# Moving small VectorE and GpSimd jobs between the units of an attention pipeline: expert choice, reciprocals, token scales, row sums

**Profiler page.** How to read it: one execution, slowest core, us unless ns; L and a number is a source line. 1 busy time by engine, 2 the same in 40 slices (tenths; PEclk the granted TensorE clock), 3 DMA queues, 4 the chain that set the end, 5 groups by cost and what they waited for, 6 DMA issues and landing times. The chain is left out here.

```text
span 316.4 us, 6251 instructions
## 1 busy us (share of the span) xinstructions
PE 256.6 (81%) x1914; PEld 148.5 (47%) x1914; DVE 185.9 (59%) x523; ACT 148.0 (47%) x352; POOL 161.1 (51%) x341
## 2 busy tenths in 40 slices
PE   2839867769799988978799989888897657899892
PEld 2414346522444544544344444544444323698792
DVE  2754905539357496686664397495773644475461
ACT  1021112321635858948714766956759620344330
POOL 8369604220523624836713843836557652176574
PEclk9999985785569999999955799999999776999998
DMA  7920040021001101012011001102000061423220
GB/s 254 386 91 1 0 113 8 12 65 40 19 0 35 36 14 43 16 33 68 3 33 37 34 10 42 54 25 58 20 4 34 20 249 36 115 88 87 86 65 20
DMA packets 19169, 18.60 MB, mean 59 GB/s; under 512 B 2737, under 2 KB 16561, under 8 KB 19009
## 3 DMA queue, kind: packets, MB, share of 16 engines
q1 hardware_dynamic: 15744, 10.22, 11.5%
q10 hardware_dynamic: 2016, 4.83, 4.2%
q0 software_dynamic: 1376, 3.16, 2.9%
HBM read 8.77 MB, written 5.34 MB: 45 GB/s over the span
## 5 line engine op out<-in xcount | busy, mean ns | idle before, releaser
L652 POOL TENSOR_SCALAR_AFFINE_SELECT arena<-arena 128x256 f32<-128x256 f32 x128 | 50.4, 420 | 79.2 <-ACT arena L526 79.1
L1210 DVE TENSOR_REDUCE mx<-PS 128x4 f32<-128x1024 f32 (+1 forms) x48 | 58.3, 1215 | 35.3 <-PE PS L835 34.8
L526 ACT ACTIVATE arena<-PS 128x768 f32<-128x768 f32 x64 | 51.5, 808 | 34.7 <-PE PS L800 34.0
L814 PE MATMUL PS<-arena,vst 128*64 128x256 f32 (+1 forms) x512 | 60.9, 364 | 4.7 <-POOL arena L652 4.7
L814 PEld LDWEIGHTS PS<-arena,vst 128*64 128x64 f32 x512 | 33.3, 146 | 29.7 <-issue 12.1
L1109 PE MATMUL PS<-second,vst 128*128 x152 | 31.7, 297 | 0.0
L832 PE MATMUL PS<-ks,qs 32*128 32x256 f16 (+1 forms) x256 | 21.0, 267 | 10.9 <-DVE mx L1210 7.9
L770 POOL DMA_INDIRECT out<-vst,where x19 | 18.8, 991 | 14.8 <-DVE vst L1480 10.0
L835 PE MATMUL PS<-causal,identb 128*128 128x256 bf16 (+1 forms) x96 | 25.2, 349 | 0.0
L800 PE MATMUL PS<-qs,ks 33*128 33x256 f16 (+1 forms) x256 | 23.2, 262 | 1.8 <-DMA qs<-mneg 1.0
L941 PE MATMUL PS<-fx,w 128*128 128x512 f32 x40 | 23.2, 736 | 0.0
(11 more groups left out here) (199 smaller groups left out, 479.9 us busy)
## 6 DMA issues: line engine op xcount, KB each, us to landing
vst<-sorted_rows SPq DMA_DIRECT2D x19, 128.5 KB, 2.0
qs<-parts SPq DMA_DIRECT2D x64, 32.0 KB
ks<-parts SPq DMA_DIRECT2D x60, 32.0 KB
sorted_rows<-blank SPq DMA_DIRECT2D x4, 385.5 KB, 4.5
w<-pack ACTq DMA_DIRECT2D x1, 1040.5 KB, 9.7
X<-x SPq DMA_DIRECT2D x4, 256.0 KB, 8.5
second<-pack ACTq DMA_DIRECT2D x4, 256.0 KB, 10.6
w<-pack ACTq DMA_DIRECT2D x1, 674.0 KB, 7.4
```

The lines of the kernel that those rows point to most:

```text
L526: act.activation(probs[:, u % RING, :].rearrange("p (j c) -> p j c", j=2), EX[u % 2], ACT.Exp, scale=SCALE).then_inc(exp_ok, 1)
L652: pool.affine_select(out=blocks, in_=blocks, compare_op=ALU.is_ge, fill=0.0, base=0, pattern=[[0, 2], [1, P]], channel_multiplier=-1).then ...
L814: ins = pe.matmul(weighted(b)[SIDE * j:SIDE * j + SIDE, u // 4, at:T], vst[:, par, key, h, :], probs[:, u % RING, (T + P) * j + first:(T + ...
L1210: dve.tensor_reduce(mx[:, par, of_tile, 2 * slot:2 * slot + 2 * heads].rearrange("p (m j) -> p m j", j=2), max_banks(b, v).rearrange("p j ...
```

**Timings so far.**

| what | value |
|---|---|
| median of 3 runs | 319.61 us (315.74 to 319.81) |
| profiled execution | 318.44 us, span 316.4 us |
| TensorE busy | 256.6 us (81%) |
| VectorE busy | 185.9 us (59%) |
| GpSimd busy | 161.1 us (51%) |
| ScalarE busy | 148.0 us (47%) |
| granted clock, mean | 0.884 |
| PEclk in 40 slices (7.91 us each) | 9999985785569999999955799999999776999998 |
| VectorE row maxima L1210 | x48, mean 1215 ns |
| VectorE reciprocals L1182 | x14, mean 944 ns |
| GpSimd row sums (L737 x2, L739), means from 125 to 250 us | 519 ns each, 216 ns |
| GpSimd token scales (L622 to L632), once | 150.43 to 152.60 us |

**Computes.**

```python
# attention, per batch
scores = einsum('bhqd,bhkd->bhqk', rope(q), rope(k)) / sqrt(8)
attn   = softmax(where(causal, scores, -inf))
x      = x + (attn @ v) @ Wo.T          # x is layer-normed and RMS-normed ahead of it
# experts
logits = rmsnorm(x) @ gate_w.T + gate_b
top    = argmax(logits)                 # one expert per token
y      = W2[top] @ relu(W1[top] @ rmsnorm(x) + b1[top]) + b2[top]
out    = residuals + x + y
```

**Change tried.** Four jobs move to other units of the same step. The seven steps of choosing an expert, which were spread over units 1 to 4, are all done in unit 1. The first reciprocal moves from unit 3 to unit 4, still ahead of the row maximum there; the second stays in unit 4 and moves behind that row maximum. On GpSimd the token scales move from unit 1 to unit 3, and the row sums from unit 3 to unit 1. The units of the title count from one. What is computed stays the same.

```diff
@@ rows_due: GpSimd's row sums
-            if u == 3 and has(i) and has(i - 2):
+            if u == 1 and has(i) and has(i - 2):
                 yield i - 2, par
@@ GpSimd's loop
-                    if u == (1 if has(i) else 0) and has(i + 3):
+                    if u == (3 if has(i) else 0) and has(i + 3):
                         token_scales(pool, i + 3)
                     if u == 2 and has(i) and has(i + 2):
                         latent_scales(pool, i + 2)
@@ VectorE's loop
                     if u == 3 and has(i) and has(i + 2):
                         latent_normed(dve, i + 2)
                         rotate(dve, i + 2, MISC, q_pe, q_tmp, q_sum)
+                    if u == 1 and has(i) and has(i - 2):
+
+                        for step in range(CHOICES):
+                            choose(dve, i - 2, step)
                     if has(i - 1) and has(i) and 1 <= u <= 4:
 
-                        if has(i - 2):
-                            choose(dve, i - 2, 2 * u - 2)
-                        if u >= 3:
-                            sums_inverse(dve, i - 1, u - 3)
-                        if has(i - 2) and 2 * u - 1 < CHOICES:
-                            choose(dve, i - 2, 2 * u - 1)
+                        if u == 4:
+                            sums_inverse(dve, i - 1, 0)
                     if u == 5 and has(i - 1) and has(i):
 
                         for c in range(2):
@@
                     if u >= 2 and has(i + 1):
                         row_max(dve, i + 1, 1 - par, u - 2)
+                    if u == 4 and has(i - 1) and has(i):
+                        sums_inverse(dve, i - 1, 1)
```

**Estimate beforehand.** The prediction took TensorE to set the pace in the attention steps, except where VectorE or GpSimd falls behind. From 319.6 us it took 8.3 us + 1 us, about 310.5, and put the time at 311.5 us, range 308.5 to 319.

**After the run.** Change in run time: -3.0%.

The kernel after takes 307.25 us (median of 4 runs, 306.99 to 309.48); the kernel before took 317.68 us in the 4 runs that now stand beside it (314.43 to 319.81). The ratio is 0.9704, 95% interval 0.9648 to 0.976: faster by 3.0%, or 9.4 us of 317.7. Ratios here leave out the runs that came out slow, while medians and ranges hold every run, so that the two can differ. The profiled execution after took 307.45 us, span 305.4 us.

What follows compares the result with a forecast made beforehand.

Steps and rivals of the forecast that it cites:

- What makes the waits: Third attention step: late latent scales, then a reciprocal before the row maximum; TensorE's idle time shrinks from 2.7 to about 1.1 us.
- That the clock would hold: Third attention step, 29.8 us against a normal 21.5 us: if the clock no longer falls, 8.3 us go; likeliest by a little.
- The other steps: Normal attention steps: reciprocals still precede the rotated keys, so each gains only 0.2 to 0.3 us, about 1 us over five.
- The row sums ahead of the latent scales in the fifth step: Fifth attention step, which had no token scales: GpSimd gets 1.3 us of work ahead of its latent scales.
- The price given for one more fall: Late latent scales in several steps make the clock fall once more, 8.3 us a time, 327 us; chance of slower 0.05.
- the sum and its range: Whole kernel: 8.3 us + 1 us off 319.6 gives about 310.5; put at 311.5 us, range 308.5 to 319.

Runs made afterwards that it cites:

- GpSimd's part alone: Kernel before with only GpSimd's two moves (row sums in unit 1, token scales in unit 3), VectorE's order kept: 320.57 us against 319.16 us.
- VectorE's part alone: Kernel before with only VectorE's moves (choices in unit 1, reciprocals in unit 4), GpSimd's order kept: 315.61 us against 319.16 us, ratio 0.9917.

**Why the prediction was right about the cause and missed the time.**

The main cause of the 3.0% is that TensorE's clock no longer falls to half (1.2 GHz) for about 20 us in the third attention step: that step gives 8.06 of the 11.0 us between the two profiled spans. Before, TensorE waited 1.31 and 1.41 us there within 4 us, and the step lasted 29.8 us; after, the waits are 0.19 and 0.45 us, the granted clock stays at 1.00, and the step lasts 21.75 us. With the old order put back in that step alone the clock fell again, the step took 29.8 us and the kernel 316.4 us, at a ratio of 0.9974 to before that can't be told from 1; with the old order everywhere, but 1.88 us of useless products in place of the waits, the clock stayed up and the step took 23.15 us. It is not a matter of the one trace: the mean granted clock was 0.904 to 0.921 in the four runs of the kernel after, and 0.851 to 0.901 in the 32 runs of the kernel before that stood beside the experiments.

- **What makes the waits: right.** The prediction read the first wait as GpSimd's late latent scales and the second as a reciprocal ahead of the row maximum, and said that both together would shrink from 2.7 to about 1.1 us. They shrank to 0.64 us, since the row sums took 1.0 us on GpSimd instead of the 1.3 us counted and the latent scales came 1.2 us earlier instead of 0.8. The seven choices filled a wait of VectorE for the latent copy, as forecast: it went from 2.42 to 1.41 us. GpSimd's part alone left 1.40 us of the second wait, VectorE's part alone 1.32 us of the first, and the clock fell in both: only the two together kept it up.
- **That the clock would hold: right, and the largest term had its size.** Of 8.3 us forecast for this, the step gave 8.06 us. (The clock row that the prediction read as three slices at half is 5, 5 and 7.) Some 6.7 us of that are the clock itself (29.81 us against 23.15 us in the kernel with useless products, at the same order of jobs); the other 1.4 us lie between that step, which still holds the products, and the 21.75 us of the kernel after. The Trainium skill, page TensorE: Matmul & The Clock Gate, section "What's actually happening", puts it as "the default state is throttled, and activity releases the throttle". The trace agrees in that idle time brings the clock down: two reciprocals added on VectorE in step 5, which made TensorE wait 1.89 us, brought it there from 0.99 to 0.50.
- **The other steps: right.** About 1 us was forecast over five steps; steps 1, 2, 4 and 5 and the stretch behind them give 0.84 us. The reason was right too: the two reciprocals still stand ahead of the rotated keys, and TensorE now waits 0.84 us there, where it waited 0.24 us. So small a sum is at the limit of what a trace shows: with the new order in steps 3 and 4 alone the attention lasted 126.49 us, and with it in all steps 126.54 us.
- **The row sums ahead of the latent scales in the fifth step: a danger that stayed away.** With GpSimd's part alone L832 waited 1.22 us in step 5 and the clock fell a second time. With VectorE's part beside it the wait is 0.26 us. (The price given for one more fall, 327 us, should by its own terms be 319.6 + 8.3 = 327.9 us.)
- **The step that failed: the sum and its range.** The prediction took 8.3 + 1 us from 319.6 us to get about 310.5 us (the terms give 310.3), then moved the point up to 311.5 us and put the lower bound at 308.5 us; the kernel takes 307.25 us. Of the 4.25 us between the point and the result, 1.0 us is the move of the point, 0.2 us the rounding, 1.9 us the base and 1.1 us the gain. The base was the median of three runs that lay 4 us apart; with one more run it is 317.7 us. The gain is 10.4 us by the two medians and 9.4 us by the ratio, where the sum has 9.3 us; by the two traces the attention gives 8.9 us of it. What the prediction put at nothing is all that lies outside the attention, as if it would last again what it lasted in the one trace of the kernel before. From there to the kernel after, the start became 0.7 us longer and the end 2.8 us shorter, though the change touches nothing in the end and only one job of GpSimd in the start. The traces of all the kernels show how far these two stretches move (us, one trace each; the start goes to the first L832 of step 1, the attention from there to the L852 ahead of the last one, the end from there to the end of the span):

| kernel | start | attention | end |
|---|---|---|---|
| before | 108.93 | 135.44 | 72.03 |
| after | 109.67 | 126.54 | 69.19 |
| GpSimd's part alone | 107.42 | 135.81 | 71.37 |
| VectorE's part alone | 106.95 | 136.72 | 69.63 |
| old order in step 3 | 106.91 | 134.46 | 71.63 |
| before, with useless products | 109.50 | 130.05 | 69.95 |
| new order in steps 3 and 4 | 111.13 | 126.49 | 69.48 |
| after, with two reciprocals in step 5 | 107.40 | 133.00 | 71.60 |

The start varies by 4.2 us and the end by 2.8 us. A lower bound that allowed for the end alone would have been 308.5 - 2.8, near 306 us.

A part of the end's 2.8 us comes with the clock. The end holds a wait of 2.67 us ahead of the last L814. Behind it the clock was at half in the trace of before and at full in that of after, with the wait itself alike:

```profile
250.48 1.54 PE L814 MATMUL PS<-arena,vst 128*64 128x256 f32 x8 [2.66 <-POOL arena L652]
```

```profile
242.32 0.87 PE L814 MATMUL PS<-arena,vst 128*64 128x256 f32 x8 [2.67 <-POOL arena L652]
```

The first row is of before, the second of after: the same 8 products take 1.54 and 0.87 us. But by the experts' products, from where the clock is at 1.00 in both kernels, only 1.3 us of the difference have come up (TensorE's L1079 at 271.24 and 261.74 us, which is 26.87 and 25.53 us into the end). Another 1.3 us come behind that, where TensorE of before waited for gathered rows, and TensorE of after had no wait of 0.4 us or more for a DMA:

```profile
297.10 0.30 PE L1079 MATMUL PS<-ident,vst 128*128 128x128 f32 x1 [1.50 <-DMA vst<-sorted_rows]
```

The kernel with two reciprocals in step 5 shows it as well: full clock behind the same wait, and still an end of 71.60 us. Whether the earlier end of the attention moves the clock and the DMAs there to their better side for good, or whether they vary from run to run, stays open: each kernel has one trace, and nothing was changed in that stretch.

**What to carry to other kernels.**

Read the granted clock beside the waits: where it falls, look at the waits of TensorE ahead of the fall, and price the fall with the whole step (8 us here for 2.7 us of waiting), not with the wait. Two short jobs on two engines can each make a wait that is enough to bring the clock down. Then moving one of them alone may show nothing (316.7 us in the profiled execution with GpSimd's part, and a ratio of 0.9917 with VectorE's), and both together 3%. To tell the clock from the order of the work, fill the wait with products that nobody reads and see whether the step gets shorter. Take the base from more than three runs when they scatter by 4 us, and widen the range by what the untouched stretches of the kernel may do.

**What the runs showed of the hardware that was not expected.**

Waits of 1.32 and 0.46 us, 1.2 us apart, were enough to bring the clock from 1.00 to 0.50 in the third step, as was a single one of 1.89 us in the fifth, and in the kernel with GpSimd's part alone one of 1.22 us in the fifth. In that same trace a wait of 1.40 us ahead of L814, 33 us later, left the clock at 1.00. The wait of 2.67 us near the end of the attention, the same in all eight traces, was followed by products at half clock in two of them (1.54 and 1.55 us for 8, before and with the old order in step 3) and at full clock in six (0.87 us). So the length of one wait doesn't decide it; what does was not found. Once the clock had fallen in the third step of the kernel before, it stayed at 0.50 for about 20 us, although the profile has TensorE busy for all of the time from 160 to 175 us. Useless products of 1.88 us in a wait made that step 6.7 us shorter.
